# Half of the low parts of x made by TensorE and ScalarE instead of VectorE, and one edge sum issued earlier

## The chip, the cores and the metric

The kernel runs on one core of a Trainium2 chip. The metric is the device time of the whole program in microseconds (us), the median of several executions. Engine names: PE is TensorE (matmuls; PEld are its weight loads), DVE is VectorE, ACT is ScalarE, POOL is GpSimd, SP is SyncE, which only issues DMAs here.

## The reference

Two graph layers over the same 8192 x 8192 edge matrix `adj` (about one entry in 256 is not zero) and node features `x` of 8192 x 256, all float32:

```
scores = x @ H_v
logits = where(adj != 0, adj * scores[None, :], min)
e = where(adj != 0, exp(logits - rowmax), 0);  weights = e / rowsum
x1 = layernorm(x + weights @ x)
A = adj + I;  d = rowsum(A) ** -0.5
x2 = layernorm(x1 + relu((d * A * d) @ (x1 @ W.T)))
```

The change lies in the first layer, in what is done ahead of its first block of rows.

## The kernel before

The first layer (`attention_layer`) handles 64 blocks of 128 rows. A block of `adj` is 128 x 8192 and lies in one of three slots of the tile `logits`; it comes in four loads of 2048 columns (1 MB each). A block goes through these steps, each on its own engine:

- ACT sums the edges of a load (`sum_adj`, L368). DVE marks its absent entries (`mark`, L464), POOL multiplies the edges by `scores` and writes the product into the **next** slot (`scale`, L332), and DVE adds the marks and takes the maximum (`mask`, L472). After four such pairs `finish_max` gives the block's `exp_bias` (L485).
- ACT exponentiates (L376). Of the eight pieces of 1024 columns, five are turned by PE (L569) and split into a high and a low float16 part by ACT (`pe_hi`, L389) and DVE (`pe_lo`, L491); three are split by ACT (L384) and POOL (L340) and turned by DMA.
- PE multiplies the turned parts with x (L594), three float16 products for each tile: high by high, high by low, low by high.

So x is needed as two float16 parts, `x_parts[:, j, 0, :]` and `x_parts[:, j, 1, :]`, for 64 row tiles j. They are made once, in the **filling** of the pipeline. x itself is loaded into slots 1 and 2 of `logits` (`x_all`), in four quarters of 16 row tiles. ACT first takes sums of squares of each quarter (L353), from which a power of two, the gain, is worked out on one partition (L436 to L449, with a square root on ACT at L356). Then ACT writes the high part of a quarter, gain times x rounded to float16 (`x_high_part`, L362), and DVE writes the low part, gain times x minus the high part, in one instruction of 128 x 4096 with two inputs in SBUF (`x_low_part`, L455).

A quarter of x lies where a scaled block is going to be written. Scaling block 0 (two instructions for each quarter) overwrites quarters 0 and 1, scaling block 1 overwrites quarters 2 and 3; POOL waits for the semaphore `x_low` before each. The adj loads of block 1 go to slot 1 and wait for the masks of block 0.

Every engine runs its own instruction stream in the order in which it is written out; `period(r, off, t)` writes the work of one block in eight steps k, and a table of offsets (`SUM_AHEAD` 17, `SCALE_AHEAD` 16, `MASK_AHEAD` 15, `EXP_AHEAD` 6, ...) says how many steps ahead of PE's product each kind of work is placed. Periods -3 to 0 are written out one by one, blocks 1 to 60 run in a hardware loop of ten rounds of six blocks. `X_PARTS` places the four quarters of x at (period, step) (-3, 5), (-3, 7), (-2, 3), (-2, 5), on ACT and on DVE alike. The second layer (`convolution_layer`) starts when the first is over, and is bound by PE.

Of the kernel before, what the change touches and what calls it, by code (L numbers as in the profile page):

```python
# [66 lines left out]
def attention_layer(nc, x, adj, h_v, scores_row, y_rows, ident):  # L67
# [11 lines left out]
    with ExitStack() as ctx:  # L79
# [38 lines left out]
        top = sb("top", [P, 1], F32)  # L118
        small = sb("small", [1, 8], F32)
        gains = sb("gains", [P, 2], F32)  # L120

        turned = ctx.enter_context(nc.psum_tensor("turned", [P, GROUP], F32))
        acc = [ctx.enter_context(nc.psum_tensor(f"acc{i}", [P, 2 * D], F32)) for i in range(2)]
        absent = ctx.enter_context(nc.psum_tensor("absent", [P, 2 * GROUP], F32))
        scores_turned, top_turned, spread = acc[1], absent[:, 0:P], absent[:, P:P + 2]

# [17 lines left out]
        gains_ready = sem("gains_ready")  # L144
        x_high = sem("x_high")
        x_low = sem("x_low")

        loaded = [sem(f"loaded{i}") for i in range(SLOTS * LOADS)]
        x_loaded = [sem(f"x_loaded{i}") for i in range(SLOTS)]
# [18 lines left out]
        y_free = [sem(f"y_free{i}") for i in range(SLOTS)]  # L168

        X_PARTS = [(-3, 5), (-3, 7), (-2, 3), (-2, 5)]  # L170
        TAIL_STEPS = 6
        TAIL = {(1, 0): (0,), (1, 1): (1,), (2, 1): (2,), (3, 0): (3,), (4, 1): (4,),
                (5, 0): (5,), (5, 1): (6,)}
# [137 lines left out]
        @block.gpsimd  # L311
        def _(pool):
            pool.memset(ident[:, :], 0.0).then_inc(ident_zero, 1)
            pool.wait_ge(ident_zero, 1)
            pool.affine_select(out=ident[:, :], in_=ident[:, :], compare_op=ALU.not_equal, fill=1.0,
                               base=0, pattern=[[-1, P]], channel_multiplier=1).then_inc(ident_ready, 1)

            def scale(r, off, t, k):
                o, there, _ = ahead(off, t, k, SCALE_AHEAD)
                if not there:  # L320
                    return
                if t == -2:
                    pool.wait_ge(scores_in[k // 2], 16)
                if t is not None and t < 0:
                    pool.wait_ge(x_low, 2 * o + k // PAIRS + 1)
                else:
                    last = max(i for i in BY_PE if i <= k + 1)
                    pool.wait_ge(pe_turned, pe_piece(r, off, last) + 1)
                    if k + 1 in BY_DMA:
                        await_dma_turned(pool, r, off, k + 1)  # L330
                pool.wait_ge(adj_summed, PAIRS * number(r, o) + k // 2 + 1)
                pool.tensor_tensor(chunk(o + 1, k, 2), chunk(o, k, 2),  # L332
                                   scores[:, k * GROUP:(k + 2) * GROUP], ALU.mult).then_inc(scaled, 1)

            def period(r, off, t):
                for k in range(STEPS):
                    o, there, kk = ahead(off, t, k, LOW_AHEAD)
                    if there and kk in BY_DMA:
                        pool.wait_ge(high_ready, dma_piece(r, o, kk) + 1)
                        pool.tensor_tensor(low_place(o, kk), chunk(o, kk), high_place(o, kk),  # L340
                                           ALU.subtract).then_inc(low_ready, 1)
                    if k % 2 == 0:
                        scale(r, off, t, k)

            periods(pool, period)

        @block.scalar
        def _(act):
            for q in range(QUARTERS):

                act.wait_ge(x_in[q], 16)
                rows = slice(q * QUARTER, (q + 1) * QUARTER)
                act.activation(x_parts[:, rows, 0, :], x_all[:, rows, :], ACT.Square,  # L353
                               accum_out=squares[:, q:q + 1]).then_inc(squared, 1)
            act.wait_ge(bound_ready, 1)
            act.activation(small[:, 2:3], small[:, 1:2], ACT.Sqrt).then_inc(rooted, 1)  # L356

            def x_high_part(q):
                rows = slice(q * QUARTER, (q + 1) * QUARTER)
                if q == 0:  # L360
                    act.wait_ge(gains_ready, 1)
                act.activation(x_parts[:, rows, 0, :], x_all[:, rows, :], ACT.Copy,  # L362
                               scale=gains[:, 0:1]).then_inc(x_high, 1)

            def sum_adj(r, off, k):
                u = off % SLOTS
                act.wait_ge(loaded[u * LOADS + k // 2], 16 * uses(r, off))
                act.activation(chunk(off, k, 2), chunk(off, k, 2), ACT.Identity,  # L368
                               accum_out=pair_adj_sum[:, u, k // 2:k // 2 + 1]).then_inc(adj_summed, 1)

            def exponentiate(r, off, k):
                u = off % SLOTS
                if k == 0:
                    act.wait_ge(bias_ready, number(r, off) + 1)
                    act.wait_ge(slots_free, number(r, off) + 1)
                act.activation(chunk(off, k, 2), chunk(off, k, 2), ACT.Exp, bias=exp_bias[:, u:u + 1],  # L376
                               accum_out=pair_exp_sum[:, u, k // 2:k // 2 + 1]).then_inc(exp_done, 1)

            def high_row(r, off, k):
                if not static_below(r, number(r, off), 1):  # L380

                    await_dma_turned(act, r, off - 1, k)
                act.wait_ge(exp_done, PAIRS * number(r, off) + k // 2 + 1)
                act.activation(high_place(off, k), chunk(off, k), ACT.Copy).then_inc(high_ready, 1)  # L384

            def high_from_psum(r, off, k):
                act.wait_ge(pe_turned, pe_piece(r, off, k) + 1)
                await_place(act, r, off, k, BY_PE, PE_PLACES)
                act.activation(pe_hi[:, pe_place(off, k), :], turned[:, :], ACT.Copy).then_inc(hi_ready, 1)  # L389

            def period(r, off, t):
                for k in range(STEPS):
                    if (t, k) in X_PARTS:
                        x_high_part(X_PARTS.index((t, k)))
                    o, there, kk = ahead(off, t, k, PE_AHEAD)
                    if there and kk in BY_PE:
                        high_from_psum(r, o, kk)
                    o, there, kk = ahead(off, t, k, HIGH_AHEAD)
                    if there and kk in BY_DMA:
                        high_row(r, o, kk)  # L400
                    o, there, kk = ahead(off, t, k, SUM_AHEAD)
                    if there and kk % 2 == 0:
                        sum_adj(r, o, kk)
                    o, there, kk = ahead(off, t, k, EXP_AHEAD)
                    if there and kk % 2 == 0:
                        exponentiate(r, o, kk)

            periods(act, period)

        @block.vector  # L410
        def _(dve):
# [36 lines left out]
            dve.wait_ge(gain_spread, 1)  # L448
            dve.tensor_copy(gains[:, :], spread).then_inc(gains_ready, 1)  # L449
            dve.wait_ge(gains_ready, 1)  # L450

            def x_low_part(q):
                dve.wait_ge(x_high, q + 1)
# [77 lines left out]

            def period(r, off, t):
                for k in range(STEPS):
                    if (t, k) in X_PARTS:
                        x_low_part(X_PARTS.index((t, k)))
                    o, there, kk = ahead(off, t, k, MASK_AHEAD)
                    if there and kk % 2 == 0:
                        mark(r, o, kk)
                    tail_part(r, off, t, k, 0)
                    oo, low, kl = ahead(off, t, k, PSUM_LOW_AHEAD)  # L540
                    if low and kl in BY_PE:
                        low_from_psum(r, oo, kl)
                    if there and kk % 2 == 0:
                        mask(r, o, kk)
                        if kk == STEPS - 2:
                            finish_max(r, o)
                    tail_part(r, off, t, k, 1)
# [4 lines left out]
        def _(pe):  # L552
# [7 lines left out]
            pe.matmul(spread, ones, small[:, 6:8], start=True, stop=True  # L560
                      ).then_inc(gain_spread, 1)

            def turn(r, off, k):
                pe.wait_ge(exp_done, PAIRS * number(r, off) + k // 2 + 1)
                if not static_below(r, pe_piece(r, off, k), 1):
                    pe.wait_ge(lo_ready, pe_piece(r, off, k))
                for i in range(TILES):
                    at = k * GROUP + i * P
                    mm = pe.transpose(turned[:, i * P:(i + 1) * P],  # L569
                                      logits[:, off % SLOTS, at:at + P], ident[:, :])  # L570
                mm.then_inc(pe_turned, 1)

            def period(r, off, t):
                if does(t, 0):
                    if t == 0:
                        pe.wait_ge(x_low, QUARTERS)
                    pe.wait_ge(slots_free, number(r, off) + 2)
                for k in range(STEPS):
                    o, there, kk = ahead(off, t, k, PE_AHEAD)
# [437 lines left out]
```

## Time and profile before

| | |
|---|---|
| time, median of 3 runs | 3316.28 us (3315.49 to 3318.28) |
| the profiled execution, its time | 3316.18 us |
| the profiled execution, its span in the trace | 3314.4 us |
| PE busy | 3103.8 us (94%) |
| DVE busy | 2456.5 us (74%) |
| ACT busy | 2140.8 us (65%) |
| POOL busy | 1637.8 us (49%) |

The trace covers 3314.4 us of the profiled execution's 3316.18 us. The shares are means over both layers. In the first layer (to about 1837 us of the span) PE, DVE, ACT and POOL are all busy most of the time; in the second PE is. The stretch that the change touches is the first 110 us, in which PE is nearly idle, and which a share of the whole span doesn't show.

### The profile page before, as it was taken

The numbers are of one execution on the slowest core, as the hardware profiler recorded it, in microseconds if no ns is written. First come the engines' busy times: TensorE is split into PE (matmuls) and PEld (weight loads), VectorE is DVE, ScalarE is ACT, GpSimd is POOL, SyncE is SP. The second block draws the span as 40 slices with busy tenths as digits, with TensorE's granted clock in tenths as the row PEclk, the third lists the DMA queues.
The fourth block names the chain that finished last, engine by engine and source line by source line (L and its number), as shares of the span: only waits on it lengthen the run. The fifth ranks groups of instructions, "written<-read, shape, count | busy, mean of one in ns | idle before, by whom it ended". The sixth has DMA issues, their size and how long they took to land. (4 is left out here: it accounts for less than half of the span.)

```text
span 3314.4 us, 58821 instructions
## 1 busy us (share of the span) xinstructions
PE 3103.8 (94%) x21252; PEld 2685.0 (81%) x21252; DVE 2456.5 (74%) x3391; ACT 2140.8 (65%) x2225; POOL 1637.8 (49%) x758
## 2 busy tenths in 40 slices
PE   0799999999999999999999799999999999999998
PEld 0688888888888888888888688888888888888887
DVE  7999999999999999999996765444555545444444
ACT  5888888888888888888887444443434444444443
POOL 4898989898989898989895000000000000000000
PEclk9999999999999999999999899999999999999999
DMA  6888888888888888888885765555555555555553
GB/s 230 223 227 220 231 217 236 220 231 218 234 218 225 219 227 221 229 223 221 221 224 135 255 228 197 196 194 202 203 200 194 202 195 199 193 194 197 193 200 121
DMA packets 532635, 696.94 MB, mean 210 GB/s; under 512 B 416688, under 2 KB 466288, under 8 KB 466288
## 3 DMA queue, kind: packets, MB, share of 16 engines
q1 hardware_dynamic: 532336, 692.97, 69.7%
q8 instruction: 185, 3.03, 0.4%
q14 instruction: 114, 0.93, 0.1%
HBM read 575.28 MB, written 16.94 MB: 179 GB/s over the span
## 5 line engine op out<-in xcount | busy, mean ns | idle before, releaser
L332 POOL TENSOR_TENSOR logits<-logits,scores 128x2048 f32<-128x2048 f32 x256 | 1175.2, 4600 | 76.2 <-ACT logits L368 76.1
L879 DVE TENSOR_TENSOR edges_lo<-edges,edges_hi 128x1024 fp32r<-128x1024 f32 x512 | 627.8, 1226 | 689.0 <-ACT edges_hi L802 688.3
L802 ACT ACTIVATE edges_hi<-edges 128x1024 fp32r<-128x1024 f32 x512 | 543.6, 1062 | 846.1 <-PE a_acc L985 822.2
L594 PE MATMUL acc<-x_parts,pe_hi 128*128 128x256 f16 x5120 | 862.8, 274 | 20.3 <-issue 20.3
L979 PE MATMUL a_acc<-edges_hi,support 128*128 128x512 f32 x2048 | 800.7, 391 | 19.6 <-DVE support L871 19.6
L985 PE MATMUL a_acc<-edges_hi,support 128*128 128x512 f32 x2048 | 797.5, 389 | 0.0
L982 PE MATMUL a_acc<-edges_lo,support 128*128 128x512 f32 x2048 | 797.5, 389 | 0.0
L594 PE MATMUL acc<-x_parts,pe_lo 128*128 128x256 f16 x2560 | 702.6, 274 | 0.0
L771 POOL MEMSET passed<- 128x1 f16 x240 | 24.6, 103 | 1289.6 <-DMA edges<-in_adj_turned 1289.6
L464 DVE TENSOR_SCALAR absent<-logits 128x2048 f32<-128x2048 f32 x256 | 586.6, 2292 | 27.2 <-issue 26.5
L472 DVE CUSTOM_DVE_ANT_0 logits<-logits,absent 128x2048 f32<-128x2048 f32 x256 | 585.3, 2286 | 0.2
L594 PEld LDWEIGHTS acc<-x_parts,pe_hi 128*128 128x128 f16 x5120 | 503.6, 98 | 82.4 <-issue 22.7
L376 ACT ACTIVATE logits<-logits,exp_bias 128x2048 f32<-128x2048 f32 x256 | 510.7, 1995 | 10.4 <-DVE exp_bias L485 10.4
L594 PE MATMUL acc<-x_parts,dma_hi 128*128 128x256 f16 x3072 | 513.5, 273 | 0.0
L368 ACT ACTIVATE logits<-logits 128x2048 f32<-128x2048 f32 x256 | 486.8, 1902 | 10.9 <-DMA logits<-in_adj 10.9
L340 POOL TENSOR_TENSOR logits<-logits,high 128x1024 f16<-128x1024 f32 x192 | 411.2, 2142 | 158.2 <-ACT high L384 158.2
L389 ACT ACTIVATE pe_hi<-turned 128x1024 f16<-128x1024 f32 x320 | 327.7, 1024 | 247.0 <-PE turned L569 247.0
L979 PEld LDWEIGHTS a_acc<-edges_hi,support 128*128 128x128 f32 x2048 | 384.9, 188 | 99.7 <-DVE support L871 19.9
L569 PE MATMUL turned<-ident,logits 128*128 128x128 f32 x2560 | 340.4, 276 | 123.1 <-DVE pe_lo L491 63.0
L985 PEld LDWEIGHTS a_acc<-edges_hi,support 128*128 128x128 f32 x2048 | 384.8, 188 | 80.2
L982 PEld LDWEIGHTS a_acc<-edges_lo,support 128*128 128x128 f32 x2048 | 384.9, 188 | 80.0
L594 PE MATMUL acc<-x_parts,dma_lo 128*128 128x256 f16 x1536 | 418.7, 273 | 0.0
(80 smaller groups left out, 2347.9 us busy)
## 6 DMA issues: line engine op xcount, KB each, us to landing
logits<-in_adj SPq DMA_DIRECT2D x256, 1024.0 KB, 5.6
edges<-in_adj_turned SPq DMA_DIRECT2D x256, 1024.0 KB, 4.6
y_rows<-y SPq DMA_DIRECT2D x64, 130.0 KB, 2.4
y_in<-y_rows SPq DMA_DIRECT2D x16, 520.0 KB, 3.7
x_again<-y_rows SPq DMA_DIRECT2D x16, 520.0 KB, 5.6
logits<-in_x SPq DMA_DIRECT2D x4, 2048.0 KB, 16.9
y<-in_x SPq DMA_DIRECT2D x64, 128.0 KB, 2.4
out<-y SPq DMA_DIRECT2D x16, 512.0 KB, 3.0
```

Of the source, the lines that this page charges most:

```text
L332: pool.tensor_tensor(chunk(o + 1, k, 2), chunk(o, k, 2), scores[:, k * GROUP:(k + 2) * GROUP], ALU.mult).then_inc(scaled, 1)
L340: pool.tensor_tensor(low_place(o, kk), chunk(o, kk), high_place(o, kk), ALU.subtract).then_inc(low_ready, 1)
L368: act.activation(chunk(off, k, 2), chunk(off, k, 2), ACT.Identity, accum_out=pair_adj_sum[:, u, k // 2:k // 2 + 1]).then_inc(adj_summed, 1)
L376: act.activation(chunk(off, k, 2), chunk(off, k, 2), ACT.Exp, bias=exp_bias[:, u:u + 1], accum_out=pair_exp_sum[:, u, k // 2:k // 2 + 1]). ...
L464: dve.tensor_scalar(absent[:, :], chunk(off, k, 2), 0.0, MASKED, ALU.is_equal, ALU.mult).then_inc(marked, 1)
L472: dve.tensor_tensor_reduce(chunk(off, k, 2), chunk(off + 1, k, 2), absent[:, :], 1.0, 2 * MASKED, ALU.add, ALU.max, pair_max[:, u, k // 2: ...
L594: mm = pe.matmul(acc[off % 2][:, 0:D], weights[:, tile], x_parts[:, j, part, :], start=(j == 0 and weights is hi and part == 0), stop=(j = ...
L802: act.activation(high[:, k % RING, :], edges[:, c % PLACES, k % 2 * GROUP:(k % 2 + 1) * GROUP], ACT.Copy).then_inc(hi_ready, 1)
L879: dve.tensor_tensor(low[:, k % RING, :], edges[:, k // 2 % PLACES, k % 2 * GROUP:(k % 2 + 1) * GROUP], high[:, k % RING, :].bitcast(F32), ...
L979: pe.matmul(acc[t % 2][h][:, :], support[:, j, 0, half], high[:, k % RING, cols], start=(j == 0), stop=False, skip_group_check=True)
L982: pe.matmul(acc[t % 2][h][:, :], support[:, j, 0, half], low[:, k % RING, cols], start=False, stop=False, skip_group_check=True)
L985: mm = pe.matmul(acc[t % 2][h][:, :], support[:, j, 1, half], high[:, k % RING, cols], start=False, stop=(j == NB - 1), skip_group_check=True)
```

## The change

Only quarters 0 and 1 keep their low part on DVE (`BY_DVE` is 2). For quarters 2 and 3 PE forms it: each row tile of x (float32, 128 x 256) is multiplied by a 128 x 128 matrix with the gain on its diagonal (`gain_diag`), and into the same PSUM area the tile's high part is added, multiplied by minus the identity (`minus`, float16). Four row tiles make a group, and there are `REST` = 8 groups. The groups take turns in two PSUM areas of 1024 columns, `turned` and `acc_pair`. ACT copies each out as float16 (`x_low_rest`), four groups at (-2, 6) and four at (-1, 0) of its stream. DVE makes the two matrices, in parts of `pe_hi` and `dma_hi` that aren't in use yet. POOL's scaling of block 1 waits for `x_rest` in place of `x_low`. Apart from that, the first edge sum of block 0 moves from behind the second high part to the place before the square root. `acc` becomes two halves of one PSUM tensor. PE waits for both kinds of low part before its first product.

```diff
+        gain_diag = dma_hi[:, 0, 0:2 * P].bitcast(F32)
+        minus = pe_hi[:, 0, 0:P]
...
-        acc = [ctx.enter_context(nc.psum_tensor(f"acc{i}", [P, 2 * D], F32)) for i in range(2)]
+        acc_pair = ctx.enter_context(nc.psum_tensor("acc", [P, GROUP], F32))
+        acc = [acc_pair[:, 2 * D * i:2 * D * (i + 1)] for i in range(2)]
...
+        BY_DVE = 2
+        REST = (QUARTERS - BY_DVE) * QUARTER // BLOCKS
+        REST_AT = {(-2, 6): range(0, REST // 2), (-1, 0): range(REST // 2, REST)}
...
-                    pool.wait_ge(x_low, 2 * o + k // PAIRS + 1)
+                    q = 2 * o + k // PAIRS
+                    if q < BY_DVE:
+                        pool.wait_ge(x_low, q + 1)
+                    else:
+                        pool.wait_ge(x_rest, REST // 2 * (q - BY_DVE + 1))
...
+            sum_adj(0, 0, 0)
             act.wait_ge(bound_ready, 1)
             act.activation(small[:, 2:3], small[:, 1:2], ACT.Sqrt).then_inc(rooted, 1)
...
+            def x_low_rest(i):
+
+                act.wait_ge(rest_summed, i + 1)
+                j = BY_DVE * QUARTER + i * BLOCKS
+                act.activation(x_parts[:, j:j + BLOCKS, 1, :],
+                               (turned, acc_pair)[i % 2][:, :].rearrange("p (t d) -> p t d", d=D),
+                               ACT.Copy).then_inc(x_rest, 1)
...
-                    if there and kk % 2 == 0:
+                    if there and kk % 2 == 0 and (t, k) != (-3, 7):
                         sum_adj(r, o, kk)
+                    for i in REST_AT.get((t, k), ()):
+                        x_low_rest(i)
...
+            dve.wait_ge(ident_ready, 1)
+            dve.tensor_scalar(minus, ident[:, :], -1.0, None, ALU.mult)
+            dve.tensor_scalar(gain_diag, ident[:, :], gains[:, 0:1], None, ALU.mult
+                              ).then_inc(diag_ready, 1)
...
-                    if (t, k) in X_PARTS:
+                    if (t, k) in X_PARTS[:BY_DVE]:
                         x_low_part(X_PARTS.index((t, k)))
...
+            pe.wait_ge(diag_ready, 1)
+            for i in range(REST):
+                q, part = divmod(i, REST // 2)
+                if part == 0:
+                    pe.wait_ge(x_high, BY_DVE + q + 1)
+                if i >= 2:
+                    pe.wait_ge(x_rest, i - 1)
+                for a in range(BLOCKS):
+                    j = BY_DVE * QUARTER + i * BLOCKS + a
+                    to = (turned, acc_pair)[i % 2][:, a * D:(a + 1) * D]
+                    pe.matmul(to, gain_diag, x_all[:, j, :], start=True, stop=False,
+                              skip_group_check=True)
+                    mm = pe.matmul(to, minus, x_parts[:, j, 0, :], start=False, stop=True,
+                                   skip_group_check=True)
+                mm.then_inc(rest_summed, 1)
...
-                        pe.wait_ge(x_low, QUARTERS)
+                        pe.wait_ge(x_low, BY_DVE)
+                        pe.wait_ge(x_rest, REST)
```

How ACT's stream reads before, from the table load for the square root to the first exponential of block 0 (`loaded0` to `loaded3` are block 0's four loads, `loaded4` and `loaded5` the first two of block 1):

```order
L356 ACT_TABLE_LOAD
L356 ACTIVATE small<-small 1x1 [waits bound_ready]
L362 ACTIVATE x_parts<-logits,gains 128x16x256 [waits gains_ready]
L362 ACTIVATE x_parts<-logits,gains 128x16x256
L368 ACTIVATE logits,pair_adj_sum<-logits 128x2048 [waits loaded0]
...
L368 ACTIVATE logits,pair_adj_sum<-logits 128x2048 [waits loaded3]
L368 ACTIVATE logits,pair_adj_sum<-logits 128x2048 [waits loaded4]
L368 ACTIVATE logits,pair_adj_sum<-logits 128x2048 [waits loaded5]
L376 ACT_TABLE_LOAD [waits slots_free]
L376 ACTIVATE logits,pair_exp_sum<-logits,exp_bias 128x2048 [waits bias_ready]
```

And the same engine and place in the changed kernel:

```order
L365 ACTIVATE logits,pair_adj_sum<-logits 128x2048 [waits loaded0]
L376 ACT_TABLE_LOAD
L376 ACTIVATE small<-small 1x1 [waits bound_ready]
...
L365 ACTIVATE logits,pair_adj_sum<-logits 128x2048 [waits loaded3]
L389 ACTIVATE x_parts<-turned 128x4x256 [waits rest_summed]
...
L365 ACTIVATE logits,pair_adj_sum<-logits 128x2048 [waits loaded4]
L389 ACTIVATE x_parts<-turned 128x4x256 [waits rest_summed]
...
L365 ACTIVATE logits,pair_adj_sum<-logits 128x2048 [waits loaded5]
L398 ACT_TABLE_LOAD [waits slots_free]
L398 ACTIVATE logits,pair_exp_sum<-logits,exp_bias 128x2048 [waits bias_ready]
```

The first edge sum stands ahead of the square root and its table load. Four copies out of PSUM stand on either side of block 1's first edge sum, and all eight ahead of the first exponential.

DVE's stream before, from the gain's copy to block 0's second mask:

```order
L449 COPY gains<-absent 128x2 [waits gain_spread]
L455 SCALAR_TENSOR_TENSOR x_parts<-logits,gains,x_parts 128x16x256 [waits x_high,gains_ready]
L455 SCALAR_TENSOR_TENSOR x_parts<-logits,gains,x_parts 128x16x256 [waits x_high]
L464 TENSOR_SCALAR absent<-logits 128x2048 [waits adj_summed]
L471 MEMSET carrier 128x1 [waits scaled,marked]
L472 ISA logits,pair_max<-logits,absent 128x2048
L472 ISA pair_max 128x1
L455 SCALAR_TENSOR_TENSOR x_parts<-logits,gains,x_parts 128x16x256 [waits x_high]
L464 TENSOR_SCALAR absent<-logits 128x2048 [waits masked,adj_summed]
```

And in the changed kernel:

```order
L473 COPY gains<-absent 128x2 [waits gain_spread]
L476 TENSOR_SCALAR pe_hi<-ident 128x128 [waits ident_ready,gains_ready]
L477 TENSOR_SCALAR dma_hi<-ident,gains 128x128
L483 SCALAR_TENSOR_TENSOR x_parts<-logits,gains,x_parts 128x16x256 [waits x_high] x2
L492 TENSOR_SCALAR absent<-logits 128x2048 [waits adj_summed]
L499 MEMSET carrier 128x1 [waits scaled,marked]
L500 ISA logits,pair_max<-logits,absent 128x2048
L500 ISA pair_max 128x1
L492 TENSOR_SCALAR absent<-logits 128x2048 [waits masked,adj_summed]
```

The two matrices stand ahead of the low parts, and between the masks of block 0 there is no low part any more.

## Rows read from the trace of the kernel before

**Rows 1.** Windows: busy us (instructions) of PE, PEld, DVE, ACT, POOL; PE clock; DMA share; GB/s.
```profile
47.80:69.00 21.20, 0.00 (x0) 0.00 (x0) 18.84 (x11) 14.78 (x10) 21.13 (x4) 1.00 0.30 118
69.00:87.00 18.00, 0.00 (x0) 0.00 (x0) 17.77 (x12) 3.29 (x3) 17.32 (x3) 1.00 0.32 117
```
**Rows 2.** Timeline of DVE and POOL, filling: start, us, engine line, what [idle before].
```profile
42.32 8.88 DVE L455 SCALAR_TENSOR_TENSOR x_parts<-logits,gains,x_parts 128x4096 f16<-128x4096 f32 x2 [3.86 <-ACT x_parts L362]
47.87 38.45 POOL L332 TENSOR_TENSOR logits<-logits,scores 128x2048 f32<-128x2048 f32 x6 [46.39 <-ACT logits L368]
...
68.81 8.66 DVE L455 SCALAR_TENSOR_TENSOR x_parts<-logits,gains,x_parts 128x4096 f16<-128x4096 f32 x1
...
87.10 0.14 DVE L485 TENSOR_SCALAR exp_bias<-row_max 128x1 f32<-128x1 f32 x1
```
**Rows 3.** Line view of L332 from 58 to 70 us: ns min/median/max, first and last start.
```profile
L332 POOL TENSOR_TENSOR logits<-logits,scores x3: 4488/4532/8712, 55.5 to 68.7; 128x2048 f32<-128x2048 f32 x3
```
**Rows 4.** Timeline of ACT in the filling, up to block 0's last edge sum.
```profile
33.65 1.28 ACT L356 ACT_TABLE_LOAD   x1
...
36.82 0.20 ACT L356 ACTIVATE small<-small 1x1 f32<-1x1 f32 x1 [1.89 <-DVE small L439]
...
38.49 7.31 ACT L362 ACTIVATE x_parts<-logits,gains 128x4096 f16<-128x4096 f32 x2 [1.46 <-DVE gains L449]
...
45.70 1.90 ACT L368 ACTIVATE logits<-logits 128x2048 f32<-128x2048 f32 x1
...
58.58 1.90 ACT L368 ACTIVATE logits<-logits 128x2048 f32<-128x2048 f32 x1
```
**Rows 5.** Line view of block 0's first adj load, issued at 18.03 us.
```profile
DMA to landing us min/median/max: 14.4/14.4/14.4
```
**Rows 6.** Timeline of ACT, DVE and POOL around block 0's first exponentials.
```profile
75.55 1.28 ACT L376 ACT_TABLE_LOAD   x1
...
87.28 2.00 ACT L376 ACTIVATE logits<-logits,exp_bias 128x2048 f32<-128x2048 f32 x1 [10.45 <-DVE exp_bias L485]
...
89.40 1.06 ACT L384 ACTIVATE high<-logits 128x1024 f16<-128x1024 f32 x1
...
90.37 1.90 ACT L368 ACTIVATE logits<-logits 128x2048 f32<-128x2048 f32 x1
90.54 2.14 POOL L340 TENSOR_TENSOR logits<-logits,high 128x1024 f16<-128x1024 f32 x1 [4.22 <-ACT high L384]
...
94.24 1.00 ACT L389 ACTIVATE pe_hi<-turned 128x1024 f16<-128x1024 f32 x1
...
98.82 1.22 DVE L491 TENSOR_TENSOR pe_lo<-turned,pe_hi 128x1024 f16<-128x1024 f32 x1
...
105.70 2.28 DVE L472 CUSTOM_DVE_ANT_0 logits<-logits,absent 128x2048 f32<-128x2048 f32 x1
```
**Rows 7.** Timeline of PE: first products of layer 1; float32 products inside layer 2.
```profile
100.15 1.57 PEld L569 LDWEIGHTS turned<-ident,logits 128*128 128x128 f32 x8 [9.16 <-ACT logits L376]
...
102.56 0.63 PE L594 MATMUL acc<-x_parts,pe_hi 128*128 128x256 f16 x2
...
103.19 0.63 PE L594 MATMUL acc<-x_parts,pe_hi 128*128 128x256 f16 x2
...
106.04 0.27 PE L594 MATMUL acc<-x_parts,pe_lo 128*128 128x256 f16 x1
...
106.37 0.27 PE L594 MATMUL acc<-x_parts,pe_lo 128*128 128x256 f16 x1
...
1947.41 3.61 PE L958 MATMUL a_rows<-wT,sums 128*128 128x256 f32 x16
```
**Rows 8.** Windows of PE alone around two of the nine loop ends: busy; granted clock; DMA.
```profile
456.00:462.00 6.00, 5.34 (x34) 0.72 0.51 185
619.00:625.00 6.00, 5.47 (x51) 1.00 0.50 180
```
**Rows 9.** Timeline of PE behind the loop end at 456 us, with its idle time.
```profile
456.66 0.39 PE L594 MATMUL acc<-x_parts,pe_hi 128*128 128x256 f16 x2 [2.48 <-issue]
```

More of the change, by code:

```diff
@@ L146, in attention_layer @@
         x_low = sem("x_low")
+        diag_ready = sem("diag_ready")
+        rest_summed = sem("rest_summed")
+        x_rest = sem("x_rest")
         loaded = [sem(f"loaded{i}") for i in range(SLOTS * LOADS)]
@@ L348, in _, with sum_adj @@
         def _(act):
+            def sum_adj(r, off, k):
+                u = off % SLOTS
+                act.wait_ge(loaded[u * LOADS + k // 2], 16 * uses(r, off))
+                act.activation(chunk(off, k, 2), chunk(off, k, 2), ACT.Identity,
+                               accum_out=pair_adj_sum[:, u, k // 2:k // 2 + 1]).then_inc(adj_summed, 1)
             for q in range(QUARTERS):
@@ L363, in x_high_part @@
                                scale=gains[:, 0:1]).then_inc(x_high, 1)
[L365 to L369, printed above, removed]
+            def x_low_rest(i):
[4 more added lines that the diff above has]
+                               ACT.Copy).then_inc(x_rest, 1)
             def exponentiate(r, off, k):
```

## The prediction

> **What bounds the kernel now.** The start is read first with the windows [rows 1]. From 47.8 to 87 us PE does nothing, while POOL is busy 38.5 of 39.2 us and DVE 36.6. ACT is busy 14.8 us of the first stretch, but only 3.3 of the 18.0 us of the second. So the filling is bound by DVE and POOL, and ACT and PE have room. The timeline says how those two hold each other up [rows 2]: POOL scales six pieces without a break from 47.87 to 86.32 us (47.87 + 38.45), 6.4 us each, while the line view shows 4.5 us for an undisturbed one and 8.7 for the longest [rows 3]. DVE's first two low parts take 8.88 us together, 4.4 each; the last takes 8.66 [rows 2]. 8.66 and 8.7 are each near the sum of one low part and one scaling (4.4 + 4.5 = 8.9): these two instructions don't overlap, the one waits until the other is through. Marks and masks of 2.3 us run beside the scalings without stretching either.
>
> The chain that counts leads to `exp_bias` at 87.10 [rows 2] and the first exponential at 87.28, for which ACT sat idle 10.45 us [rows 6]. Behind it DVE works without a break up to the first `pe_lo` at 98.82 and the mask at 105.70 [rows 6], and PE's products begin at about 102 [rows 7]. From there the loop runs at the pace of its own work, with all engines nearly full, and the second layer follows it. So what the filling gains or loses moves everything behind it, and the end, by the same amount. I take block 1's last mask (105.70) as the point where the shift is read.
>
> **Part 1, the square root.** The first adj load lands at 18.03 + 14.4 = 32.4 us [rows 5], so the moved edge sum can run at 33.65, where the table load stands now [rows 4]. It takes 1.9 us and 0.2 for its accumulator; with the table load (1.28) ACT is ready at 37.1 in place of 36.82. Cost 0.3 us. In return 1.9 us are gone from behind the high parts. High parts are 3.65 us each (7.31 for two), edge sums 1.9 [rows 4]. From 38.8: high parts 0 and 1 to 46.1, edge sum 48.0, high part 2 to 51.6, edge sum 53.5, high part 3 to 57.1, the last edge sum of block 0 to 59.1. Before, the latter began at 58.58 [rows 4], so ACT is here 1.5 us earlier.
>
> **Part 2, DVE and POOL.** The two matrices are two small DVE instructions of 128 x 128, under 0.3 us together by the small ones around; they lie in the 3.86 us in which DVE waits for the first high part [rows 2]: nothing. Low parts 0 and 1 run 42.6 to 51.5. Low parts 2 and 3 are gone: 2 x 4.4 of DVE's own time, and as much of POOL's. Whether POOL's first scaling comes before or after low part 1 is the same for the end, as both take their turns: from 51.5 four scalings of 4.5 end at 69.4. DVE's marks and masks fit beside them. The last mask (2.3) and the maximum's small instructions give `exp_bias` at 72.3, against 87.10: 14.8 us earlier. That would be the gain if ACT were free.
>
> **Part 3, what is late next: PE's groups and ACT's copies.** The trace has no such groups, so PE's pace is taken from the nearest rows. Sixteen float32 instructions of 256 columns take 3.45 us in layer 2 (3.61 less the last one's drain), two for each product, so 0.43 us a product [rows 7]. A float16 one takes 0.11 at the full rate (three start within 106.04 to 106.37) and 0.21 at half (102.56 to 103.19) [rows 7]. A row tile is one of each, 0.54 us, and a group of four 2.15; at half rate 4.3. A copy of 1024 columns from PSUM is 1.0 us, with 0.95 between starts, as for `pe_hi` [rows 6].
>
> PE can begin at 51.6, when high part 2 is there. The first matmuls of both layers run at half rate, so groups 0 and 1 end by 60.2 at worst, about 58 if the rate rises on the way. Either is near enough to ACT's first copy at 59.1. From 60.1, when that copy frees its area, PE runs six groups of 2.15 without a gap: they end at 62.3, 64.4, 66.6, 68.8, 70.9 and 73.1. ACT follows: copies 2 and 3 end at 63.3 and 65.5, edge sum of block 1 67.5, copies 4 to 7 by 74.2, the next edge sum 76.3, the table load 77.5. **The first exponential starts at 77.5 in place of 87.28**, 9.8 us earlier; the wait on DVE is replaced by one on PE's groups.
>
> **Part 4, behind it.** POOL scales block 1's second piece from 76.3 (its edge sum) to 80.8, then the first low rows (2.14) [rows 6]; those need ACT's high row, 77.5 + 2.1 + 1.1 = 80.7, so they end at 82.9. The third edge sum is done at 77.5 + 3.1 + 2.1 = 82.7; scaling to 87.4, low rows 89.5, scaling 94.0. Mask at 94.1 against 105.70: **11.6 us earlier**. PE's side: `pe_hi` begins 7.0 us after the first exponential [rows 6], `pe_lo` ends at 86.7 against 100.0: 13.3 earlier. The later of the two, the mask, sets the next block, and behind it DVE has no slack to win back or lose. SP's queue holds nothing that gets later: the loads of block 1 go out behind masks, the first at 58 as now. They land in under 5 us, and its edge sum stands at 65.5 in the new order.
>
> The sum: 3314.4 - 11.6 = 3302.8 us span, with the 1.8 us outside it 3304.6; from the median of 3316.28 it is **3304.7**.
>
> **What can move it.** If PE's groups cost nothing, ACT is the limit (the second edge sum of block 1 ends near 73.7) and the gain is 14.2. PE's rate is the open price. The loop ends show how it falls: after an idle time of 2.48 us [rows 9] PE ran at a mean granted clock of 0.72 for 6 us, that is 0.28 x 6 = 1.7 us of full-rate work lost; after the one at 619 us it stayed at 1.00 [rows 8]. Of the nine loop ends five are of the first kind. The new groups have an idle time of up to 2 us around 59 us; should the rate fall once there, the gain is 9.9, twice 8.2. The nine loop ends will also meet the clock in another phase; most of 1.7 us each is caught by the other engines, so 2 us either way.
>
> The Trainium skill, page "TensorE: Matmul & The Clock Gate", section "HAM oscillation — how this bites in real kernels", speaks against this change: short bursts of matmuls with waits between them can run each burst at the low clock. By that rule the price is the half-rate one, and the result is rival A below. The rows of the loop end agree that a gap may do it.
>
> The Trainium skill, page "GPSIMD Engine Reference", section "8. Key points", says that POOL shares its SBUF interfaces with DVE and that DVE instructions with two SBUF inputs contend. The 8.7 us scalings agree, and the mask, whose second input lies in PSUM, stretches nothing.
>
> **Rivals.** A, half rate throughout (PE in eight bursts, never raised to 2.4 GHz): 51.6 + 8 x 4.3 = 86.0 for the last group, 12.9 us later than above, and all behind it with it: 3304.7 + 12.9 = 3317.6, no change. For it: the filling's PE has run only at half rate so far. Against it: it would be busy over nine tenths of the time, and the first products reached the full rate after some 5 us [rows 7].
>
> B, slower than before: weight loads that don't hide. A float32 weight load is 0.20 us at half rate (1.57 for eight) [rows 7], and each row tile has three. If they add to the half rate, a group is 4 x (1.07 + 0.6) = 6.7 us and the last ends at 105.2, 32.1 later: 3336.8. It decides from 5.0 us a group (51.6 + 8 x 5.0 = 91.6 is 18.5 later, which is 6.6 over the time before). Up to 3.0 us a group it stays faster by over 0.2%. In the rows the loads run beside the products.
>
> C, the stretch of the scalings has another cause and stays: block 1's first scaling then takes 8.7 us from 73 and the second starts at 81.8 rather than 76.3: gain 6.1, 3310.2.
>
> **How the numbers follow.** A measurement of this kernel tells about 0.2% (6.6 us) from no change. My forecast, 3300 to 3307: 0.68. The rate falls once or more among the groups, 3306 to 3309.5: 0.13. A: 0.07. C or a group of 3 to 5 us, 3309.7 to 3316: 0.08. B: 0.04. Faster 0.81, same 0.15, slower 0.04. The range for 8 in 10 is 3300 to 3310: it takes in the free-PE bound (3302.1, less 2 for the loop ends) and the lapses of the rate, and leaves A, B and most of C out.
>
> **What would show it.** Scalings of 4.5 us each without an 8.7 among them (part 2); `exp_bias` near 72 us; eight groups on PE of 2.15 us and copies of 1.0; the first exponential at 77.5 with no wait on `exp_bias`, and ACT waiting for PE between copies; the mask now at 105.70 at 94. The first loop end, and the start of layer 2, should come 11 to 12 us earlier. Wrong would be: groups of 4.3 us, an ACT wait over 5 us in the copies, or a shift that is there at 94 us and gone at 1800.

## The result, and the profile after

| | us |
|---|---|
| before, 20 runs | 3315.69 (3314.0 to 3318.28) |
| after, 20 runs | 3309.77 (3304.19 to 3314.61) |
| ratio | 0.9983, 95% interval 0.9976 to 0.9990 |
| profiled execution after | 3307.85, span 3306.1 |

The change gives 5.9 us, half of the 11.6 forecast, and less than the 0.2% (6.6 us) from which the prediction counted a gain. The runs also spread over 10 us, where those before spread over 4. Both facts matter below.

In the filling nearly every step came where the prediction put it. DVE and POOL in the timeline after (against [rows 2]):

```profile
42.11 8.88 DVE L483 SCALAR_TENSOR_TENSOR x_parts<-logits,gains,x_parts 128x4096 f16<-128x4096 f32 x2 [3.32 <-ACT x_parts L382]
...
72.42 0.14 DVE L513 TENSOR_SCALAR exp_bias<-row_max 128x1 f32<-128x1 f32 x1
...
93.81 2.29 DVE L500 CUSTOM_DVE_ANT_0 logits<-logits,absent 128x2048 f32<-128x2048 f32 x1
```
```profile
46.74 26.65 POOL L345 TENSOR_TENSOR logits<-logits,scores 128x2048 f32<-128x2048 f32 x5 [45.26 <-DVE x_parts L483]
```

`exp_bias` comes at 72.42 (forecast 72.3, before 87.10), block 1's last mask at 93.81 (94.1, before 105.70). Block 0's four scalings and block 1's first take 26.65 us together: one is still stretched, by the second of the low parts that DVE keeps. The line view of the six (columns as in [rows 3]) shows the others at 4.5:

```profile
L345 POOL TENSOR_TENSOR logits<-logits,scores x6: 4532/4548/8654, 46.7 to 75.9; 128x2048 f32<-128x2048 f32 x6
```

ACT after, with its copies out of PSUM (against [rows 4] and [rows 6]):

```profile
58.47 1.00 ACT L389 ACTIVATE x_parts<-turned 128x1024 f16<-128x1024 f32 x1
...
72.86 1.02 ACT L389 ACTIVATE x_parts<-acc 128x1024 f16<-128x1024 f32 x1 [1.15 <-PE acc L603]
...
77.09 2.00 ACT L398 ACTIVATE logits<-logits,exp_bias 128x2048 f32<-128x2048 f32 x1
```

The exponential starts at 77.09 (forecast 77.5, before 87.28), without a wait on `exp_bias`. ACT waits for PE between copies, five times and 5.6 us in all. PE's groups, one row for each kind of matmul (float32 by the gain, float16 by minus one):

```profile
51.32 1.19 PE L601 MATMUL turned<-logits,dma_hi 128*128 128x256 f32 x2 [13.17 <-ACT x_parts L382]
...
57.52 0.27 PE L603 MATMUL acc<-x_parts,pe_hi 128*128 128x256 f16 x1
...
59.52 0.70 PE L601 MATMUL turned<-logits,dma_hi 128*128 128x256 f32 x2 [0.64 <-ACT x_parts L389]
...
63.97 0.60 PE L601 MATMUL turned<-logits,dma_hi 128*128 128x256 f32 x2
...
68.31 0.60 PE L601 MATMUL turned<-logits,dma_hi 128*128 128x256 f32 x2
```

From 57 us on the groups run at the full rate, 4.34 us for two (63.97 to 68.31), 2.17 each. They start at half rate (1.06 to 1.19 us for a pair of float32 instructions, against 0.60 later), and the rate stays up over the idle 0.64 us.

So 11.9 us are there when block 1 is masked. What becomes of them shows at the loop ends. Before, PE takes up its work behind the first loop end at 293.28 us of the span, after at 281.93: 11.35 earlier. But layer 2 starts at 1844.04 in place of 1852.95, only 8.9 earlier, and the span ends 8.3 earlier. The first loop end and the start of layer 2 in PE's timeline before, and the same after, with one loop end between:

```profile
293.28 0.39 PE L594 MATMUL acc<-x_parts,pe_hi 128*128 128x256 f16 x2 [2.20 <-issue]
...
1852.95 0.80 PE L979 MATMUL a_acc<-edges_hi,support 128*128 128x512 f32 x1 [19.58 <-DVE support L871]
```
```profile
281.93 0.39 PE L639 MATMUL acc<-x_parts,pe_hi 128*128 128x256 f16 x2 [2.20 <-issue]
...
609.67 0.39 PE L639 MATMUL acc<-x_parts,pe_hi 128*128 128x256 f16 x2 [3.38 <-issue]
...
1844.04 0.80 PE L1024 MATMUL a_acc<-edges_hi,support 128*128 128x512 f32 x1 [19.50 <-DVE support L916]
```

Between those two points the changed kernel loses 2.4 us. Layer 2 takes 0.6 longer, which is within what it varies by: 1461.0 to 1462.4 us over all traces here. PE's waits over the first layer (engine line, waited for: us in all, times, longest), before:

```profile
PE turned L569 <- DVE pe_lo L491: 63.0, 57, 1.6
PE acc L594 <- issue: 20.3, 9, 2.5
```

and after:

```profile
PE turned L613 <- DVE pe_lo L519: 63.4, 56, 2.6
PE acc L639 <- issue: 22.0, 9, 3.4
```

The wait for DVE is the same. "issue" is time in which PE waited for nothing the profile shows: nine times, at the nine loop ends. After, two of the nine are longer than any before: 3.38 us (the line at 609.67 above) and 3.02 us (at 1425.47). I call a stall at a loop end long when it is over 2.9 us. The rounds of six blocks that ended in these two took 164.2 and 163.9 us; the other six took 162.7 to 163.5.

The trace's DMA records say what PE waits for. Queue q8 carries instructions in pieces of 16,384 bytes: 185 of them. The matmuls and weight loads of PE are 42,504 instructions. With 256 in a piece (64 bytes each, taken here without proof) 185 pieces hold 47,360, enough for these and for PE's waits and branches, and the traces with 192 instructions more have 186 pieces, those with 448 more 187. So I take q8 for PE's queue. Around a short loop end before (PE idle from 617.55 to 619.53), the DMA view of the 4.5 us ahead of the stall (queue, kind: packets, MB, share) has one such piece:

```profile
q8 instruction: 1, 0.02, 1.6%
```

It starts at 616.77, 0.8 us **before** PE runs dry, and none starts in the stall. At the long loop end after (PE idle from 606.29 to 609.67) the view from 606.3 to 609.6 us has one inside the stall:

```profile
q8 instruction: 1, 0.02, 2.2%
```

It starts at 606.90, 0.6 us after PE ran dry, and another one went 2.3 us ahead of it, at 604.60. In both cases PE resumes 2.8 us after the last piece began (616.77 + 2.76; 606.90 + 2.77). I read the last piece as the one with the loop's first instructions, which PE branches to, and the piece ahead of it as one fetched straight on, beyond the loop's end; the records don't name their content. By this reading the length of a stall follows from when the branch's piece starts, and in the changed kernel a straight-ahead piece goes before it.

That gave the theory for the experiments. **Theory 1**: the change puts 192 PE instructions ahead of the loop (32 float32 matmuls of two instructions and 32 float16 ones, each with its weight load), which is no multiple of the 256 in one piece. The loop's code now lies elsewhere against the pieces, and the loop ends take back part of the gain. (The change also adds about three wait instructions, which are not counted here or in the pads.) **Theory 2**: the shorter filling leaves the engines in a worse relation in the loop. **Theory 3**: PE's clock meets the loop ends at another phase.

### The profile page after: what moved, and what is told of

Read it like the earlier page. It is cut to its first block and busy times, and to the rows that moved or that the text cites. A ratio compares the mean times of both kernels' runs of the same rounds, so it can differ in the third digit from the quotient of the medians.

```text
span 3306.1 us, 59024 instructions
## 1 busy us (share of the span) xinstructions
PE 3126.8 (95%) x21348; PEld 2701.0 (82%) x21348; DVE 2442.4 (74%) x3391; ACT 2147.2 (65%) x2233; POOL 1628.1 (49%) x758
## 5 line engine op out<-in xcount | busy, mean ns | idle before, releaser
L411 ACT ACTIVATE pe_hi<-turned 128x1024 f16<-128x1024 f32 x320 | 327.6, 1024 | 249.2 <-PE turned L613 249.2
L519 DVE TENSOR_TENSOR pe_lo<-turned,pe_hi 128x1024 f16<-128x1024 f32 x320 | 388.5, 1214 | 41.7 <-ACT pe_hi L411 31.1
```

## The experiments

All pads are float32 transposes of the identity at the very start of PE's stream, where it is idle for 35 us. Each is two PE instructions, and its result is overwritten:

```diff
             pe.wait_ge(ident_ready, 1)
+            for i in range(96):
+                pe.transpose(turned[:, i % TILES * P:(i % TILES + 1) * P], ident[:, :], ident[:, :])
             pe.wait_ge(scored, NB)
```

**The same number of instructions, 192, in the kernel before** (the diff above).

> The kernel before with 96 float32 transposes of the identity added on PE at the very start, where PE is idle for 35 us: 192 PE instructions (a weight load and a matmul each), as many as the change puts ahead of the loop. The filling is otherwise as before. Theory 1 (the place of the loop's code against PE's 16 KB instruction fetches decides the stall at each of the nine loop ends): the stalls take the after pattern (two fetches near each, some over 3 us), time 2 to 6 us above before, and a spread of some 10 us in place of 4. Theory 2 (the shorter filling leaves the engines in a worse relation in the loop): no change, within 1 us of before. Theory 3 (PE's clock meets the loop ends at another phase): no change on average.

3319.81 us (3317.68 to 3321.56, 11 runs) against 3316.01 for before beside it, ratio 1.0012 (1.0003 to 1.0021). The filling is as before (first loop end at 293.26), yet four of the nine stalls are long, and PE's waits say so:

```profile
PE acc L596 <- issue: 23.8, 9, 3.4
```

3.8 us are lost with nothing of the change in it but the number of instructions. Theory 2 had expected no change here, so it is not what costs these 3.8 us. The spread (3.9 us) did not widen as expected.

**The changed kernel with 64 more** (`range(32)`), 256 in all.

> The changed kernel with 32 such transposes at the start: 64 more PE instructions, so that the change adds 256 in all ahead of the loop, 16 KB at 64 bytes each. Theory 1: the loop's code lies against the fetches as before, stalls of 2.0 to 2.5 us with one fetch near each, and the whole 11.6 us appear: 3304 us. Theory 2 and 3: as the changed kernel, about 3310 us.

3305.08 us (3304.45 to 3306.47, 6 runs), ratio 0.9968 (0.9955 to 0.9980): 10.9 us under before, and a spread of 2 us. The interval overlaps that of the changed kernel, but the single runs lie apart: of the changed kernel's first 20, 17 are slower than the slowest of these six. The longest stall is 2.5 us:

```profile
PE acc L641 <- issue: 20.4, 9, 2.5
```

The predicted gain is there once the code lies as it did. Layer 2 starts at 1842.41, though the first loop end is at 283.47, later than in the changed kernel (281.93). Ahead of it PE's granted clock was 0.72 from 106 to 112 us, where it was 1.00 in the changed kernel; e4 and e5 have that stretch too, e7 and e12 don't.

**Only the edge sum moved.** (The function `sum_adj` is defined further up for it.)

```diff
+            sum_adj(0, 0, 0)
             act.wait_ge(bound_ready, 1)
...
-                    if there and kk % 2 == 0:
+                    if there and kk % 2 == 0 and (t, k) != (-3, 7):
                         sum_adj(r, o, kk)
```

> The kernel before with only the first edge sum moved ahead of the square root. By part 1 of the prediction ACT gets 0.3 us later at the square root and 1.5 us earlier behind the high parts, but POOL's first scaling is then held by low part 1: about as before, 0 to 1 us less. All theories expect the same.

3315.68 us (11 runs), ratio 0.9999 (0.9990 to 1.0008). No change, as expected. POOL's row shows why: it starts 0.87 us earlier than before and ends at 86.38, where it ended at 86.32.

```profile
47.00 39.38 POOL L332 TENSOR_TENSOR logits<-logits,scores 128x2048 f32<-128x2048 f32 x6 [45.52 <-DVE x_parts L456]
```

**The changed kernel with 128 more** (`range(64)`), 320 in all.

> The changed kernel with 64 transposes at the start, 128 more PE instructions, 320 in all, so 64 past a whole fetch. Theory 1: a third alignment, with a time of its own between 3304 and 3312 us and other fetch distances at the loop ends. Theories 2 and 3: as the changed kernel, 3310 us.

3305.24 us (3303.95 to 3306.5, 6 runs), ratio 0.9969 (0.9957 to 0.9981). A third alignment, as good as the first: being off by 64 does no harm, being off by 192 does.

**The changed kernel with 256 more** (`range(128)`). After e2 and e4 a doubt is left: the transposes might help of themselves.

> The changed kernel with 128 transposes of the identity at PE's start: 256 more PE instructions, one whole 16 KB fetch, so the loop's code lies against the fetches as in the unpadded changed kernel (448 = 256 + 192). Theory 1 (place of the code): the stalls of over 3 us are back at some loop ends, with a fetch about 2 us before PE runs dry; about 3309 us and a spread of 6 us or more. Rival theory 1b (the transposes themselves helped in the two padded kernels, by what they do to PE's clock or otherwise): 3305 us with a spread of 2 us, as with 64 and 128 instructions.

3310.47 us (3305.59 to 3315.29, 11 runs), ratio 0.9982 (0.9973 to 0.9991), as the changed kernel. The doubt falls: with twice and four times the transposes of the two good kernels, one whole piece further, the spread of 10 us and two long stalls are back, one of them the longest of all traces up to here:

```profile
PE acc L641 <- issue: 21.8, 9, 3.8
```

Not all of the 5.4 us over e2 comes from the loop ends, though. In the three traces with 128 transposes (e5, e6, e12) the second quarter of x is there 1.5 to 1.7 us later, and with it the whole filling: here block 1's last mask stands at 95.49 in place of 93.81. Why was not followed.

**The kernel before with 256 more.**

> The kernel before with the same 128 transposes, 256 PE instructions, one whole fetch. Theory 1: as before, 3316 us, stalls of 2.0 to 2.6 us only. Theory 1b or any theory by which added PE work costs of itself: slower than before by more than the 3.8 us that 192 instructions cost.

3316.68 us (3314.39 to 3319.78, 11 runs), ratio 1.0001 (0.9992 to 1.0010); and the longest stall is 2.5 us. From the first loop end (294.69, 1.4 later than before for the reason just named) to layer 2 it takes what before takes. 256 instructions cost nothing in the loop and nothing that the median shows, 192 cost 3.8 us.

**A better order of the filling.** Since ACT waits for PE's groups (the rows above), they should start earlier. With the 64-instruction pad, and:

```diff
-        X_PARTS = [(-3, 5), (-3, 7), (-2, 3), (-2, 5)]
+        X_PARTS = [(-3, 5), (-3, 7), (-2, 0), (-2, 1)]
-        REST_AT = {(-2, 6): range(0, REST // 2), (-1, 0): range(REST // 2, REST)}
+        REST_AT = {(-2, 2): (0, 1), (-2, 4): (2, 3), (-2, 6): (4, 5), (-1, 0): (6, 7)}
```

> The changed kernel with the 64-instruction pad, and ACT's order in the filling changed: high parts 2 and 3 follow high parts 0 and 1 at once, and the eight copies stand in pairs between the edge sums. PE's groups can then begin at 49.2 us in place of 51.3, and run with fewer gaps; by the durations of the changed kernel's trace the last group ends at 70.1 in place of 72.8 and the first exponential starts at 74.3 in place of 77.1. If PE's groups and the copies set the start, as the prediction had it: 2.5 us under the kernel with the 64-instruction pad, 3302.5 us. If something else took over the start (POOL, DVE): 3305 us.

3302.49 us (3301.87 to 3303.31, 5 runs), ratio 0.9956 (0.9943 to 0.9970): 13.8 us under before, the fastest of all, and 2.6 under e2, the padded kernel without the new order. In its timeline PE starts at 49.99 and the first exponential at 74.49 (77.09 in the changed kernel):

```profile
74.49 2.00 ACT L398 ACTIVATE logits<-logits,exp_bias 128x2048 f32<-128x2048 f32 x1
```

That is the time expected if PE's groups and the copies set the start, as part 3 of the prediction had it.

**The changed kernel again.**

> The changed kernel itself once more, beside its padded versions on one chip, for a second trace. Theory 1: about 3309.5 us, spread of some 10 us, with stalls of over 3 us at a different choice of the nine loop ends than in the first trace, and no time lost anywhere else in the loop. Another cause (theory 2, a worse relation of the engines): the rounds between loop ends are longer also where the stall is short.

3308.22 us (3304.68 to 3312.52, 11 runs), ratio 0.9976 (0.9967 to 0.9985). Two long stalls again, of 3.22 and 3.06 us: one at another loop end than in the first trace (935 us), one at the same (1425). Which loop ends are hit is not fixed, and that fits the wide spread. The rounds that ended in them took 164.1 and 163.3 us, the other six 161.6 to 163.2.

**Four single executions**, to set the time beside the number of long stalls: the changed kernel twice, before with 192 more, and the changed kernel with 256 more.

> The changed kernel, one look, to set its time beside the number of long stalls at its nine loop ends. Theory 1: the time of an execution is 3304 to 3305 us plus about 1 us for each stall of over 2.9 us; with none it is as fast as the padded kernels.

> As e9, a second look: 3304 to 3305 us plus about 1 us for each stall of over 2.9 us.

> The kernel before with 192 more PE instructions at its start, one more look: 3316 us plus about 1 us for each stall of over 2.9 us.

> The changed kernel with 256 more PE instructions, one more look: 3304 to 3306 us plus about 1 us for each stall of over 2.9 us.

3308.06, 3308.54, 3321.24 and 3312.93 us, with two, two, two and four stalls over 2.9 us. The price of 1 us for each was too small in every one (it gave at most 3307, 3307, 3318 and 3310). Over all 14 traces a round of six blocks that ends in a long stall takes some 1.1 us more than one that ends in a short one (163.8 against 162.7 where it began at the full rate), so the price itself is about right; what it leaves out is the clock, below. What does hold is the sum: the stretch from the first loop end to the start of layer 2, in which all kernels run the same instructions.

| kernels | that stretch, us |
|---|---|
| before, e3, e6 (0, 0 and 256 added) | 1559.7, 1557.8, 1559.7 |
| e2, e4, e7 (256, 320 and 256 added) | 1558.9, 1558.1, 1560.3 |
| after, e8, e9, e10 (192 added) | 1562.1, 1560.7, 1562.4, 1563.2 |
| e1, e11 (192 added to before) | 1562.5, 1563.9 |
| e5, e12 (448 added) | 1561.2, 1564.7 |

All eight traces with 192 (or 192 + 256) instructions added are above all six without, 3.5 us on average (1562.6 against 1559.1).

The DMA records also say which loop ends are hit. In these eight traces two pieces start around each of the 72 loop ends, the second never less than 2.2 us behind the first. In the 20 long stalls the first started 1.3 to 2.3 us before PE ran dry, in the 52 others 2.4 to 3.8 us before. So a stall is long when the straight-ahead piece is late, and the branch's piece then starts only after PE has run dry.

**Theory 3**, the clock, is not the cause, but it has a part. In the 6 us behind each loop end PE's mean granted clock was either 1.00 or, with a part of the time at half rate, 0.50 to 0.76 (mostly 0.72). Such stretches number 5 in before, 3 in e3 and e4, 4 in e2, 6 in e6 and e7, against 6 in after, e1, e8 and e12, 4 in e5, 5 in e9 and 7 in e10 and e11. The number alone doesn't separate the two sorts: with six each, e6 and e7 take 1559.7 and 1560.3 us, and after, e1, e8 and e12 take 1560.7 to 1564.7. But within the six good traces the sum grows with it, from 1557.8 with three to 1560.3 with six. And a long stall brings the low rate about more often: 18 of the 20 were followed by it, 56 of the 106 shorter ones. The lowest clocks stand behind long stalls. Behind the one of 3.82 us in e5 (window, busy, PE clock, DMA share, GB/s):

```profile
450.85:456.85 6.00, 6.00 (x29) 0.51 0.49 180
```

That round took 164.1 us though it ended in a short stall. So did two more such rounds, behind clocks of 0.50 and 0.59, with 164.5 and 164.0 us. Of the 3.5 us, 2.5 are the longer stalls themselves (20.5 against 18.0 us for the eight inside the stretch). The rest was not split; by these rows the clock behind the stalls is the nearest candidate.

## Why the prediction was wrong

- **What bounds the filling, and parts 1 to 3**: right. DVE's two-input low part and POOL's scaling take turns; without two of them `exp_bias` comes 14.7 us earlier (forecast 14.8), ACT's wait moves to PE's groups (2.17 us each, forecast 2.15), and the first exponential is 10.2 earlier (9.8). The earlier and closer groups and copies of e7 brought it 2.6 us further forward, and e3 shows that the moved edge sum alone gives nothing; its forecast cost of 0.3 us did not appear (the square root came at 36.71, before at 36.82). The groups start at half rate, but it rises before it matters.
- **Part 4, the mask at 94.1**: right, 93.81, and the first loop end came 11.35 us earlier (forecast 11 to 12).
- **The step that failed** is the one that led from there to the end: "From there the loop runs at the pace of its own work", so that what the filling gains "moves everything behind it, and the end, by the same amount". The loop did not stay the same loop. The 192 PE instructions were priced by their time on the engine only; as code ahead of a loop they also shift where the loop lies in the 16 KB pieces. That takes back 3.5 us on average in the traces and, by the medians of the changed kernel (e8 and the first 20 runs) against e2, 3.1 to 4.7 us. The nine loop ends were in the sum only as a question of the clock, "2 us either way". Of the signs that the prediction named for being wrong, the last came in part: a shift of 11.9 us at 94 us is 8.9 at the start of layer 2.
- **The loop ends were in sight**. The profile before had 20.3 us of idle time for "issue" at them, the only waits of PE in the loop that no data explained. I read them for the clock and didn't ask what ended them.
- **Rival A** (half rate throughout) and **B** (weight loads that don't hide) did not happen: the longest idle time between PE's groups was 0.64 us, and a group took 2.17 us with all its weight loads. **C** (the stretch stays) didn't either: five of the six scalings took 4.5 us. In B one sum is off by 0.3: a last group at 91.6 us gives 3323.2, which is 6.9 over the time before and not 6.6; nothing hangs on it.
- **The range** (3300 to 3310) held the median of 3309.77 only at its edge, and by luck: its slow end was there for a rate that falls among the groups, which did not happen; the chance of 0.15 for "within 0.2%" was too small, as it had no case for a loss behind the filling.

What the loop ends do is in the Trainium skill, page "Runtime: NRT & Kernel Launch", section "Instruction fetch mechanics": instructions come in blocks of 16 KiB, 256 instructions, fetched straight ahead, and a taken branch to a block that isn't held makes the engine wait for a fetch. The runs agree, with the 16,384-byte pieces of the trace, with 1.9 to 2.6 us a loop end in the good alignments, and with 256 added instructions changing nothing at the loop ends where 192 do.

Open: what makes the straight-ahead piece late at some loop ends and not at others of the same kernel, and what the slowest executions (up to 3314.6) lost, since none of them was traced. The traced ones of the changed kernel lie at 3308.5 and below.

## What to carry to other kernels

When a change adds or removes instructions ahead of a hardware loop, its price has a second part: the loop's place in the blocks in which instructions are fetched. Compare the "issue" waits at the loop ends before and after, and try pads of idle-time instructions, first one up to a multiple of 256, before a gain is written off: here it brought back 3 to 5 us and cut the spread from 10 us to 2. A count of 320 did as well, so it is only shown that 192 and 448 were bad places, and a pad can cost of itself: 128 transposes put the filling back by 1.5 us. And where two engines hold each other up by turns, moving the work to an idle third one pays twice, until that third one sets the pace.

## What was not expected of the hardware

- PE resumes 2.6 to 3.3 us after the last 16 KB instruction piece began, in short stalls and long ones alike.
- With 192 or 448 instructions added ahead of the loop, one instruction piece starts 1.3 to 3.8 us before PE runs dry and a second 2.2 to 3.4 us behind the first. With 0, 256 or 320 there is only one near it, 0.1 to 0.8 us before PE runs dry.
- Behind a stall of over 2.9 us PE's granted clock was below 0.8 over the next 6 us in 18 of 20 cases, behind a shorter one in 56 of 106.
- A float32 product of 128 x 256 with a float16 one beside it takes 0.54 us at the full rate with its three weight loads, the sum of the two products alone (0.43 and 0.11).
